# ScalarE makes a quarter of the attention messages in a graph kernel

## The chip, the cores and the metric

One Trainium2 chip, one core. The metric is the device time of one execution in microseconds. The kernel before takes 2040.49 us, the median of 3 runs (2039.88 to 2042.3).

## The reference

A graph of 3125 nodes with 256 features and 50,000 edges, sorted by their destination, goes through two layers. Each layer is a graph step and a dense step on the normalized features. The change lies in the graph step of the second layer, an attention over edges:

```
q, k, v = (x @ Wq + bq), (x @ Wk + bk), (x @ Wv + bv)      # each [n, 8 heads, 32]
scores = einsum('ehd,ehd->eh', q[src], k[dst]) / sqrt(32)
m = segment_max(scores, dst);  e = exp(scores - m[dst])
z = segment_sum(e, dst);       p = e / max(z[dst], 1e-16)
out = segment_sum(v[src] * p[:, :, None], dst)             # [n, 256]
```

Everything is computed in float32.

## The kernel before, in words

Edges are padded to 400 tiles of 128. The kernel walks tiles of edges and tiles of nodes together, in 424 steps; a step is one edge tile against one node tile. GT = 4 steps make a block g, so the second layer's pass, `attend`, has SB = 106 blocks. The chain that finds a running maximum per head works on 16 steps, 4 blocks, at a time (index q).

Per step, 512 float32 values per edge are gathered by an indirect DMA of GpSimd (L1277) into the buffer G: columns 0 to 255 hold v of the source, columns 256 to 511 hold q. G has NB = 10 blocks of 4 tiles. What happens to a block, in the order in which its data pass:

- ScalarE (`hots`, L1473 and L1476) builds the one-hot matrices `hot` of a block from the destination numbers: four instructions with Abs, one with Relu. TensorE transposes them (`transposes`, L1398) and ScalarE copies the transposes from PSUM to SBUF (`hot_turned`, L1481).
- TensorE spreads k to the edges with them (`expanded`, L1406); VectorE multiplies by q (`scored`, L1294) and sums over each head (`summed`, L1299).
- Per four blocks: TensorE transposes the scores (`turned`, L1415), VectorE scans for the running maximum (`local`, L1304 and L1305), ScalarE spreads its ends (`spreads`, L1486 and L1487), TensorE sums them per head (`ends`, L1420), VectorE scans the carries (`carried`, L1313 to L1316), TensorE returns them (`starts`, L1424), VectorE does the last scans and differences (`shifted`, L1321 to L1334), ScalarE takes the exponentials (`weights`, L1493 to L1502), TensorE transposes back (`back`, L1430) and ScalarE writes the weights p to G, columns 256 to 263 of each tile, 8 heads (`weights_back`, L1508, one instruction for a block, counted in `p_ok`).
- VectorE makes the messages of a block: v times p, all four tiles in one product of 1024 columns, in place in G (`message`, L1352, counted in `msg_ok`).
- TensorE multiplies the one-hots with messages and weights, 264 columns for each step, into one of four PSUM tiles (`aggregated`, L1445), and VectorE adds the result to the sum of its node tile (`added`, L1361). With a new maximum the sum is rescaled (`rescaled`, L1341 to L1346).

Each engine runs a list of its own, written out in order. All lists go over slots g = 0 to 112, and a slot holds work for several blocks. i is g % 4 and q is g // 4 - 1. In slot g, once the pass is full:

- VectorE: scored(g); added for step 0 of block g-7; in i=0 local, in i=1 carried; further adds; summed(g); in i=1 shifted; message(g-6); the last adds; in i=2 rescaled.
- TensorE: in i=0 turned, in i=2 back; aggregated(g-7), whose first matmul waits for `msg_ok` of this block; in i=1 starts, in i=2 factors (L1437); transposes(g+2); expanded(g+1); in i=0 ends.
- ScalarE: in i=2 weights_back for four blocks; hot_turned(g+2), which waits for the transposes of TensorE's slot g; in i=0 spreads, in i=1 weights; hots(g+3).
- GpSimd: the gathers of a block, four, as soon as the block of G is free: the sums of the block ten before have been taken.

Of the kernel before, what the change touches and what calls it, by code (L numbers as in the profile page):

```python
# [9 lines left out]
ACT = mybir.ActivationFunctionType  # L10
AX = mybir.AxisListType

P = 128
# [3 lines left out]
D = 256  # L17
# [4 lines left out]
GT = 4  # L22
# [5 lines left out]
SB = -(-STEPS // GT)  # L28
# [6 lines left out]
HEADS = 8  # L35
HD = 32
A = D + HEADS
# [8 lines left out]
def wait(e, sem, count):  # L46

    if not isinstance(count, int) or count > 0:
        e.wait_ge(sem, count)
# [1090 lines left out]
NB = 10  # L1140
# [96 lines left out]
def attend(nc, d, k):  # L1237

    with ExitStack() as ctx:
        m = Mem(nc, ctx, "att")  # L1240
        G = m.sb("G", [P, NB * GT, 2 * D])
# [15 lines left out]
        Sm = m.sem  # L1257
# [1 line left out]
        hot_ok, t_ps, t_sb, k_ps, prod_ok, part_ok = (Sm(n) for n in ("hot_ok", "t_ps", "t_sb", "k_ps", "prod_ok", "part_ok"))  # L1259
        s_ps, fr_ok, spread_ok, e_ps, carry_ok, b_ps, delta_ok, w_ok, w_ps, p_ok = (Sm(n) for n in (  # L1260
            "s_ps", "fr_ok", "spread_ok", "e_ps", "carry_ok", "b_ps", "delta_ok", "w_ok", "w_ps", "p_ok"))
        a8_done = Sm("a8_done")
        d8_ok, a8_ok, dg_ok, al_ps, scaled, msg_ok, sum_ps, acc_ok, own = (Sm(n) for n in (
            "d8_ok", "a8_ok", "dg_ok", "al_ps", "scaled", "msg_ok", "sum_ps", "acc_ok", "own"))
        acc, pen, gk = k["acc1"], k["pen"], k["gk"]
# [2 lines left out]
        MSG, SUM = 6, 7  # L1268
        SLOTS = SB + SUM
        with nc.Block() as block:  # L1270
# [11 lines left out]
            def _(e):  # L1282
# [64 lines left out]

                def message(g):
                    e.wait_ge(p_ok, g + 1)
                    p = G[:, slots(g), D:A].unsqueeze(3).to_broadcast([P, GT, HEADS, HD])  # L1350
                    v = G[:, slots(g), 0:D].rearrange("p t (h c) -> p t h c", c=HD)
                    e.tensor_tensor(v, v, p, ALU.mult).then_inc(msg_ok, 1)  # L1352

                def added(g, to, j):
# [37 lines left out]
            @block.tensor  # L1392
            def _(e):
                def transposes(g):
                    e.wait_ge(hot_ok, g + 1)
                    wait(e, t_sb, g)
                    for j in range(GT):
                        x = e.transpose(ps_t[:, j * P:(j + 1) * P], hot[:, g % 12, j, :], k["ident"][:, :])  # L1398
                    x.then_inc(t_ps, 1)

                def expanded(g):
                    to = walk_values(nc, e, k, "walk_n", g)
                    e.wait_ge(t_sb, g + 1)
                    wait(e, prod_ok, g)
                    for j in range(GT):
                        x = e.matmul(ps_k[:, j * D:(j + 1) * D], hotT[:, g % 2, j * P:(j + 1) * P], place(k["K"], to[j], D),  # L1406
                                     start=True, stop=True)
                    x.then_inc(k_ps, 1)

                def turned(q):  # L1410
                    e.wait_ge(part_ok, min(4 * q + 4, SB))
                    wait(e, delta_ok, q)
                    wait(e, scaled, 2 * (q - 1))
                    wait(e, p_ok, 4 * q)
                    e.transpose(sT, S[:, q % 2, :], k["ident"][:, :]).then_inc(s_ps, 1)  # L1415

                def ends(q):
                    e.wait_ge(spread_ok, q + 1)
                    wait(e, carry_ok, q)
                    e.matmul(eT, k["hsel"][:, :], spread[:, :, :].rearrange("p a c -> p (a c)"), start=True, stop=True).then_inc(e_ps, 1)  # L1420

                def starts(q):
                    e.wait_ge(carry_ok, q + 1)
                    e.matmul(bT, k["hselT"][:, :], gk[:, q % 2, :].rearrange("p (a c) -> p a c", a=2)[:, :, 0:SS],  # L1424
                             start=True, stop=True).then_inc(b_ps, 1)

                def back(q):
                    e.wait_ge(w_ok, q + 1)
                    wait(e, p_ok, 4 * q)
                    e.transpose(wT, W[:, :], k["ident"][:, :]).then_inc(w_ps, 1)  # L1430

                def factors(q):
                    if q > 0:
                        e.wait_ge(p_ok, min(4 * q + 4, SB))
                        e.wait_ge(dg_ok, q)
                        e.wait_ge(d8_ok, 2 * q)
                        e.matmul(aT, fh[:, :], dg[:, :], start=True, stop=True).then_inc(al_ps, 1)  # L1437

                def aggregated(g):
                    for j in range(GT):  # L1440
                        s = g * GT + j
                        if j == 0:
                            e.wait_ge(msg_ok, g + 1)
                        wait(e, acc_ok, s - 2)
                        e.matmul(ps_a[s % 4][:, 0:A], hot[:, g % 12, j, :], G[:, (g % NB) * GT + j, 0:A],  # L1445
                                 start=True, stop=True).then_inc(sum_ps, 1)

                transposes(0)
                transposes(1)
                expanded(0)  # L1450
                for g in range(SLOTS):
                    q, i, c = g // 4 - 1, g % 4, g - SUM
                    chain = 0 <= q < NQ
                    if chain and i in (0, 2):
                        (turned, None, back)[i](q)
                    if c >= 0:
                        aggregated(c)
                    if chain and 0 < i < 3:
                        (starts, factors)[i - 1](q)
                    if g + 2 < SB:  # L1460
                        transposes(g + 2)
                    if g + 1 < SB:
                        expanded(g + 1)
                    if chain and i == 0:
                        ends(q)

            @block.scalar
            def _(e):
                def hots(g):
                    wait(e, sum_ps, (g - 11) * GT)  # L1470
                    for j in range(GT):
                        s = g * GT + j
                        x = e.activation(hot[:, g % 12, j, :], k["iota"][:, 0:P], ACT.Abs, bias=k["nstep"][:, s:s + 1])  # L1473
                    x.then_inc(gap_ok, 1)
                    e.wait_ge(gap_ok, g + 1)
                    e.activation(hot[:, g % 12, :, :], hot[:, g % 12, :, :], ACT.Relu, scale=-1.0, bias=1.0).then_inc(hot_ok, 1)  # L1476

                def hot_turned(g):
                    e.wait_ge(t_ps, g + 1)
                    wait(e, k_ps, g - 1)  # L1480
                    e.activation(hotT[:, g % 2, :], ps_t[:, :], ACT.Copy).then_inc(t_sb, 1)  # L1481

                def spreads(q):
                    e.wait_ge(fr_ok, q + 1)
                    wait(e, e_ps, q)
                    e.activation(spread[:, 0, :], k["csel"][:, :], ACT.Copy, scale=F1[:, P - 1:P])  # L1486
                    e.activation(spread[:, 1, :], k["csel"][:, :], ACT.Copy, scale=R1[:, 0:1]).then_inc(spread_ok, 1)  # L1487

                def weights(q):
                    if q > 0:  # L1490
                        e.wait_ge(d8_ok, 2 * q - 1)
                        wait(e, dg_ok, q - 1)
                        e.activation(a8[:, :], d8[:, :], ACT.Exp, scale=1.0 / HD ** 0.5).then_inc(a8_ok, 1)  # L1493
                        wait(e, al_ps, q - 1)
                    e.wait_ge(delta_ok, q + 1)
                    wait(e, w_ps, q)
                    e.activation(W[:, :], dl[:, :], ACT.Exp, scale=1.0 / HD ** 0.5).then_inc(w_ok, 1)
                    if q > 0:
                        e.wait_ge(a8_ok, q)
                        e.activation(b8[:, :], a8[:, :], ACT.Copy, bias=-1.0).then_inc(a8_done, 1)  # L1500
                        e.wait_ge(a8_done, q)
                        e.activation(dg[:, :], k["ident"][0:HEADS, 0:HEADS], ACT.Copy, scale=b8[:, 0:1]).then_inc(dg_ok, 1)  # L1502

                def weights_back(q):
                    e.wait_ge(w_ps, q + 1)
                    for g in blocks_of(q):
                        c = g % 4 * 32
                        e.activation(G[:, slots(g), D:A], wT[:, c:c + 32].rearrange("p (t h) -> p t h", h=HEADS), ACT.Copy).then_inc(p_ok, 1)  # L1508

                for g in range(3):  # L1510
                    hots(g)
                hot_turned(0)
                hot_turned(1)
                for g in range(SLOTS):
                    q, i = g // 4 - 1, g % 4
                    chain = 0 <= q < NQ
                    if chain and i == 2:
                        weights_back(q)
                    if g + 2 < SB:
                        hot_turned(g + 2)  # L1520
                    if chain and i < 2:
                        (spreads, weights)[i](q)
                    if g + 3 < SB:
                        hots(g + 3)

            @block.sync
            def _(e):
# [612 lines left out]
```

## Time and profile before

| | |
|---|---|
| profiled execution, its own time | 2043.35 us |
| its span | 2041.6 us |
| mean granted TensorE clock | 0.92 |
| TensorE matmul busy | 1648.0 us (81%) |
| VectorE busy | 1547.8 us (76%) |
| GpSimd busy | 1192.1 us (58%) |
| ScalarE busy | 1081.9 us (53%) |
| the second layer's pass (`attend`), from the first one-hot to the last add | 1050.9 to 1717.8 us |

The profile is one execution as the hardware recorded it. PE is TensorE, PEld its weight loads, DVE is VectorE, ACT is ScalarE, POOL is GpSimd; L1352 is line 1352 of the kernel. Busy time is given per engine; "idle before" is the time in which an engine stood still ahead of an instruction, and the releaser is the instruction for which it waited. x8 behind an instruction in a timeline means eight of it in a row as one row; a float32 matmul is recorded as two. The granted clock is a share of 2.4 GHz: 1.00 is 2.4 GHz and 0.50 is 1.2 GHz.

### The profile page before, as it was taken

Reading aid. Unit: us, or ns where it says so; the run is one execution under the profiler, and the core shown is the slowest. Engines: PE = TensorE matmul, PEld = TensorE weight load, DVE = VectorE, ACT = ScalarE, POOL = GpSimd, SP = SyncE. Lnnn points to the kernel's source line nnn. Section 1 sums busy time; section 2 is a strip of 40 time slices with the busy share of each in tenths; the row PEclk is TensorE's granted clock in tenths of the full one; section 3 lists DMA queues with packets and bytes.
Section 4 is the critical chain, followed back from the end, with each engine's and each line's share of the span. In section 5 each row is a group of like instructions: output and inputs, shape, how many; then the busy total and the mean of one; then the engine's idle time right before and its main releaser. Section 6 shows DMA issues by size and latency. Waiting matters only on the chain. (4 is left out here: it accounts for less than half of the span.)

```text
span 2041.6 us, 37101 instructions
## 1 busy us (share of the span) xinstructions
PE 1648.0 (81%) x8728; PEld 1337.8 (66%) x8729; DVE 1547.8 (76%) x3830; ACT 1081.9 (53%) x3883; POOL 1192.1 (58%) x1235
## 2 busy tenths in 40 slices
PE   1687999999999999946977877777777774779996
PEld 0466877878878888823545656556556552679996
DVE  4636888999989998777457999999999998632221
ACT  0136888888888888523135444444444430534443
POOL 0008887788877888100037776777777752056774
PEclk9557999999999999967988999999999997589998
DMA  3035555555555555100346666666666663448885
GB/s 93 26 114 161 152 157 150 156 154 162 156 153 153 152 164 153 35 31 0 137 134 201 187 179 181 174 176 172 176 176 176 176 168 124 143 132 200 207 206 107
DMA packets 123048, 298.80 MB, mean 146 GB/s; under 512 B 19927, under 2 KB 46966, under 8 KB 122742
## 3 DMA queue, kind: packets, MB, share of 16 engines
q0 software_dynamic: 76672, 229.81, 41.4%
q1 hardware_dynamic: 45078, 66.86, 10.2%
q8 instruction: 54, 0.88, 0.2%
q14 instruction: 124, 1.02, 0.2%
q10 hardware_dynamic: 1120, 0.23, 0.1%
HBM read 267.57 MB, written 30.20 MB: 146 GB/s over the span
## 5 line engine op out<-in xcount | busy, mean ns | idle before, releaser
L1277 POOL DMA_INDIRECT att_G<-vq,k_src_s x424 | 456.8, 1077 | 257.5 <-issue 113.0
L665 POOL DMA_INDIRECT edges_G<-tab,k_src_i x400 | 402.6, 1006 | 242.9 <-SPq L648 131.6
L1445 PE MATMUL att_ps_a<-att_G,k_X 128*128 128x264 f32 x848 | 223.0, 408 | 78.5 <-DVE att_G L1352 78.5
L796 PE MATMUL edges_ps_a<-edges_ring,edges_hot 128*128 x848 | 255.9, 383 | 2.2 <-DVE edges_hot L609 2.2
L1445 PEld LDWEIGHTS att_ps_a<-att_G,k_X 128*128 128x128 f32 x848 | 157.5, 195 | 122.4 <-DVE att_G L1352 96.3
L1406 PE MATMUL att_ps_k<-l_K,att_hotT 128*128 x848 | 210.7, 392 | 26.6 <-ACT att_hotT L1481 15.2
L797 PE MATMUL edges_ps_a<-edges_ring,edges_hot 128*128 x848 | 207.2, 326 | 0.0
L1481 ACT ACTIVATE att_hotT<-att_ps_t 128x512 f32<-128x512 f32 x106 | 63.3, 597 | 265.2 <-PE att_ps_t L1398 265.2
L742 DVE TENSOR_TENSOR l_acc<-l_acc,edges_ps_a 128x256 f32 x424 | 174.8, 412 | 36.9 <-PE edges_ps_a L797 31.7
L1406 PEld LDWEIGHTS att_ps_k<-l_K,att_hotT 128*128 128x128 f32 x848 | 155.9, 194 | 56.0 <-issue 38.0
L1361 DVE TENSOR_TENSOR l_acc<-l_acc,att_ps_a 128x264 f32 x424 | 177.6, 419 | 19.3 <-DVE l_acc L1361 12.8
L796 PEld LDWEIGHTS edges_ps_a<-edges_ring,edges_hot 128*128 128x128 f32 x848 | 148.6, 190 | 57.1 <-issue 56.8
L797 PEld LDWEIGHTS edges_ps_a<-edges_ring,edges_hot 128*128 128x128 f32 x848 | 161.4, 190 | 22.0
L891 ACT ACTIVATE edges_ring<-edges_G,edges_enr 128x192 f32<-128x192 f32 x400 | 147.8, 440 | 0.2
L1294 DVE TENSOR_TENSOR att_G<-att_G,att_ps_k 128x1024 f32<-128x1024 f32 x106 | 128.7, 1214 | 20.3 <-DMA att_G<-vq,k_src_s 8.2
L1999 DVE TENSOR_TENSOR experts_y<-experts_ps_y,l_b 128x256 f32<-128x256 f32 x56 | 23.8, 425 | 152.9 <-PE experts_ps_y L1964 115.4
L1473 ACT ACTIVATE k_X<-k_iota,l_nstep 128x128 f32<-128x128 f32 x424 | 133.9, 388 | 9.1 <-PEq L123 9.1
L884 ACT ACTIVATE edges_ew<-edges_ex,edges_rz 128x64 f32<-128x64 f32 x400 | 106.4, 336 | 55.3 <-DVE edges_rz L699 54.7
L900 ACT ACTIVATE edges_ring<-edges_ps_p,edges_rr 128x64 f32<-128x64 f32 x600 | 134.2, 342 | 0.0
L1352 DVE TENSOR_TENSOR att_G<-att_G 128x1024 f32<-128x1024 f32 x106 | 128.5, 1213 | 0.0
L1299 DVE TENSOR_REDUCE att_S<-att_G 128x32 f32<-128x1024 f32 x106 | 128.2, 1210 | 0.3
L811 PE MATMUL edges_ps_x<-edges_XT,l_WH 128*128 128x512 f32 x200 | 114.0, 653 | 8.6 <-ACT edges_XT L862 5.2
(369 smaller groups left out, 3646.5 us busy)
## 6 DMA issues: line engine op xcount, KB each, us to landing
l_acc<-in_W SPq DMA_DIRECT2D x56, 512.0 KB, 4.5
att_G<-vq,k_src_s POOLq DMA_INDIRECT x424, 3.7
tab<-nodes_row SPq DMA_DIRECT2D x25, 256.0 KB, 2.0
edges_G<-tab,k_src_i POOLq DMA_INDIRECT x400, 3.7
vq<-qkv_row SPq DMA_DIRECT2D x25, 256.0 KB, 2.0
l_W<-in_W SPq DMA_DIRECT2D x1, 4096.0 KB
k_X<-in_x SPq DMA_DIRECT2D x1, 3200.0 KB
xs<-k_X SPq DMA_DIRECT2D x1, 3200.0 KB, 11.8
```

The lines of the kernel that those rows point to most:

```text
L665: e.indirect_dma_start(out=G[:, b, j, :], out_offset=None, in_=d["tab0"], in_offset=bass.IndirectOffsetOnAxis(ap=cols(k["src_i"], g * GT + ...
L742: e.tensor_tensor(place(acc, n, D), place(acc, n, D), ps_a[j][:, 0:D], ALU.add).then_inc(acc_ok, 1)
L796: e.matmul(ps_a[j][:, 0:D], hot[:, b % 2, j, :], cols(flat, slot, D), start=True, stop=False)
L797: e.matmul(ps_a[j][:, 64:D], hot[:, b % 2, j, :], cols(flat[:, D:RING * RW], slot, 192), start=False, stop=True).then_inc(sum_ps, 1)
L891: x = e.activation(ring[:, b * GT + t, D:RW], G[:, b % GB, t, 256:448], ACT.Identity, scale=enr[:, b % 2, t:t + 1])
L900: x = e.activation(slot_v(b)[:, t, c, :], four(ps_p[b % 2])[:, t, 64:128], ACT.Identity, scale=rr[:, b % 2, t, c:c + 1])
L1277: e.indirect_dma_start(out=G[:, (g % NB) * GT + j, :], out_offset=None, in_=d["vq"], in_offset=bass.IndirectOffsetOnAxis(ap=k["src_s"][:, ...
L1294: e.tensor_tensor(q, q, ps_k[:, :].rearrange("p (t c) -> p t c", t=GT), ALU.mult).then_inc(prod_ok, 1)
L1361: e.tensor_tensor(a, a, ps_a[s % 4][:, 0:A], ALU.add).then_inc(acc_ok, 1)
L1406: x = e.matmul(ps_k[:, j * D:(j + 1) * D], hotT[:, g % 2, j * P:(j + 1) * P], place(k["K"], to[j], D), start=True, stop=True)
L1445: e.matmul(ps_a[s % 4][:, 0:A], hot[:, g % 12, j, :], G[:, (g % NB) * GT + j, 0:A], start=True, stop=True).then_inc(sum_ps, 1)
L1473: x = e.activation(hot[:, g % 12, j, :], k["iota"][:, 0:P], ACT.Abs, bias=k["nstep"][:, s:s + 1])
```

## The change

ScalarE gets a new function, `first_message(g)`: it makes the messages of the first of the four tiles of block g, by eight copies, one for each head, 32 columns each, in place in G, each scaled by the weight of this edge and head (one value for each partition, from column 256 + h of the tile). The last counts in a new semaphore, `first_ok`. It stands at the end of ScalarE's slot g, for block g-6. VectorE's `message` covers tiles 1 to 3, 768 columns. TensorE's `aggregated` waits, ahead of the first matmul of a block, for `msg_ok` and for `first_ok` of that block. Nothing else is changed.

```diff
@@ -1259,7 +1259,7 @@
         hot_ok, t_ps, t_sb, k_ps, prod_ok, part_ok = (Sm(n) for n in ("hot_ok", "t_ps", "t_sb", "k_ps", "prod_ok", "part_ok"))
         s_ps, fr_ok, spread_ok, e_ps, carry_ok, b_ps, delta_ok, w_ok, w_ps, p_ok = (Sm(n) for n in (
             "s_ps", "fr_ok", "spread_ok", "e_ps", "carry_ok", "b_ps", "delta_ok", "w_ok", "w_ps", "p_ok"))
-        a8_done = Sm("a8_done")
+        a8_done, first_ok = Sm("a8_done"), Sm("first_ok")
         d8_ok, a8_ok, dg_ok, al_ps, scaled, msg_ok, sum_ps, acc_ok, own = (Sm(n) for n in (
             "d8_ok", "a8_ok", "dg_ok", "al_ps", "scaled", "msg_ok", "sum_ps", "acc_ok", "own"))
         acc, pen, gk = k["acc1"], k["pen"], k["gk"]
@@ -1347,8 +1347,9 @@
 
                 def message(g):
                     e.wait_ge(p_ok, g + 1)
-                    p = G[:, slots(g), D:A].unsqueeze(3).to_broadcast([P, GT, HEADS, HD])
-                    v = G[:, slots(g), 0:D].rearrange("p t (h c) -> p t h c", c=HD)
+                    rest = slice((g % NB) * GT + 1, (g % NB) * GT + GT)
+                    p = G[:, rest, D:A].unsqueeze(3).to_broadcast([P, GT - 1, HEADS, HD])
+                    v = G[:, rest, 0:D].rearrange("p t (h c) -> p t h c", c=HD)
                     e.tensor_tensor(v, v, p, ALU.mult).then_inc(msg_ok, 1)
 
                 def added(g, to, j):
@@ -1441,6 +1442,7 @@
                         s = g * GT + j
                         if j == 0:
                             e.wait_ge(msg_ok, g + 1)
+                            e.wait_ge(first_ok, g + 1)
                         wait(e, acc_ok, s - 2)
                         e.matmul(ps_a[s % 4][:, 0:A], hot[:, g % 12, j, :], G[:, (g % NB) * GT + j, 0:A],
                                  start=True, stop=True).then_inc(sum_ps, 1)
@@ -1507,6 +1509,14 @@
                         c = g % 4 * 32
                         e.activation(G[:, slots(g), D:A], wT[:, c:c + 32].rearrange("p (t h) -> p t h", h=HEADS), ACT.Copy).then_inc(p_ok, 1)
 
+                def first_message(g):
+                    e.wait_ge(p_ok, g + 1)
+                    t = (g % NB) * GT
+                    for h in range(HEADS):
+                        v = G[:, t, h * HD:(h + 1) * HD]
+                        x = e.activation(v, v, ACT.Copy, scale=G[:, t, D + h:D + h + 1])
+                    x.then_inc(first_ok, 1)
+
                 for g in range(3):
                     hots(g)
                 hot_turned(0)
@@ -1522,6 +1532,8 @@
                         (spreads, weights)[i](q)
                     if g + 3 < SB:
                         hots(g + 3)
+                    if 0 <= g - MSG < SB:
+                        first_message(g - MSG)
 
             @block.sync
             def _(e):
```

## Rows read from the trace of the kernel before

**Rows 1.** Windows (busy time of each engine, then TensorE's granted clock, DMA share, GB/s).
```profile
1320.00:1440.00 120.00, 93.74 (x440) 71.22 (x440) 115.00 (x216) 56.88 (x171) 89.13 (x81) 1.00 0.62 177
```

**Rows 2.** Waits from 1100 to 1700 us: who waits for whom, us in total, times, longest.
```profile
ACT att_hotT L1481 <- PE att_ps_t L1398: 246.7, 96, 4.0
```

**Rows 3.** Timeline of PE: start us, duration us, instruction, idle before and its releaser.
```profile
1416.43 2.05 PE L1445 MATMUL att_ps_a<-att_G,k_X 128*128 128x264 f32 x8 [1.72 <-DVE att_G L1352]
...
1422.58 0.33 PE L1430 MATMUL att_ps_s<-k_ident,att_W 128*128 128x128 f32 x1 [1.33 <-ACT att_W L1497]
1423.51 2.05 PE L1445 MATMUL att_ps_a<-att_G,k_X 128*128 128x264 f32 x8 [0.61 <-DVE att_G L1352]
...
1425.80 0.65 PE L1398 MATMUL att_ps_t<-k_ident,k_X 128*128 128x128 f32 x4
1426.30 1.89 PE L1406 MATMUL att_ps_k<-l_K,att_hotT 128*128 x8
1428.03 1.95 PE L1445 MATMUL att_ps_a<-att_G,k_X 128*128 128x264 f32 x8
1429.81 0.60 PE L1398 MATMUL att_ps_t<-k_ident,k_X 128*128 128x128 f32 x4
...
1433.98 2.06 PE L1445 MATMUL att_ps_a<-att_G,k_X 128*128 128x264 f32 x8 [0.66 <-DVE att_G L1352]
1435.88 0.60 PE L1398 MATMUL att_ps_t<-k_ident,k_X 128*128 128x128 f32 x4
...
1440.65 2.05 PE L1445 MATMUL att_ps_a<-att_G,k_X 128*128 128x264 f32 x8 [1.72 <-DVE att_G L1352]
```

**Rows 4.** Timeline of ACT over the same round.
```profile
1421.96 0.20 ACT L1493 ACTIVATE att_a<-att_d 8x1 f32<-8x1 f32 x1 [1.81 <-DVE att_d L1329]
1422.21 0.31 ACT L1497 ACTIVATE att_W<-att_dl 128x128 f32<-128x128 f32 x1
...
1424.15 0.63 ACT L1476 ACTIVATE k_X<-k_X 128x512 f32<-128x512 f32 x1
1424.68 0.44 ACT L1508 ACTIVATE att_G<-att_ps_s 128x32 f32<-128x32 f32 x4
1426.49 0.60 ACT L1481 ACTIVATE att_hotT<-att_ps_t 128x512 f32<-128x512 f32 x1 [1.37 <-PE att_ps_t L1398]
...
1428.29 0.63 ACT L1476 ACTIVATE k_X<-k_X 128x512 f32<-128x512 f32 x1
...
1437.71 0.31 ACT L1486 ACTIVATE att_spread<-l_csel,att_F 128x16 f32<-128x16 f32 x1 [0.59 <-DVE att_R L1305]
...
1438.12 1.26 ACT L1473 ACTIVATE k_X<-k_iota,l_nstep 128x128 f32<-128x128 f32 x4
```

**Rows 5.** Timeline of DVE in the slot that starts at 1416.63 us.
```profile
1417.76 0.42 DVE L1361 TENSOR_TENSOR l_acc<-l_acc,att_ps_a 128x264 f32 x1
...
1421.73 0.20 DVE L1329 TENSOR_SCALAR att_d<-l_gk,att_R 8x1 f32<-8x1 f32 x1
```

**Rows 6.** Timeline of all engines in the drain, where DVE waits for PE.
```profile
1700.24 2.05 PE L1445 MATMUL att_ps_a<-att_G,k_X 128*128 128x264 f32 x8 [1.35 <-DVE att_G L1352]
1701.14 0.43 DVE L1361 TENSOR_TENSOR l_acc<-l_acc,att_ps_a 128x264 f32 x1 [0.62 <-PE att_ps_a L1445]
```

**Rows 7.** Groups of instructions of DVE: line, shapes, count, busy us, mean ns, idle before.
```profile
L1352 DVE TENSOR_TENSOR att_G<-att_G 128x1024 f32<-128x1024 f32 x106 | 128.5, 1213 | 0.0
```

**Rows 8.** Timeline of ACT in the first layer's pass.
```profile
506.08 1.06 ACT L884 ACTIVATE edges_ew<-edges_ex,edges_rz 128x64 f32<-128x64 f32 x4 [0.69 <-DVE edges_rz L699]
```

**Rows 9.** Timeline of PE in the drain of the second layer's pass.
```profile
1705.13 0.33 PE L1430 MATMUL att_ps_s<-k_ident,att_W 128*128 128x128 f32 x1 [2.51 <-ACT att_W L1497]
1706.07 3.73 PE L1445 MATMUL att_ps_a<-att_G,k_X 128*128 128x264 f32 x8 [0.61 <-DVE att_G L1352]
...
1714.21 2.05 PE L1445 MATMUL att_ps_a<-att_G,k_X 128*128 128x264 f32 x8 [2.13 <-DVE att_G L1352]
```

**Rows 10.** Windows within the slow L1445 of the drain.
```profile
1706.50:1709.50 3.00, 3.00 (x8) 2.05 (x7) 1.58 (x3) 0.00 (x0) 0.00 (x0) 0.50 0.03 5
```

## The prediction

> **What bounds the kernel now.** I read three views in this order. The windows view [rows 1] shows, in the middle of the second layer's pass, VectorE (DVE) busy for 115.00 of 120 us, TensorE (PE) for 93.74, GpSimd for 89.13 and ScalarE (ACT) for 56.88, with the granted clock of TensorE at 1.00. So the pass goes by VectorE, and ScalarE looks half free. The waits [rows 2] say what ScalarE waits for: 246.7 us in 96 waits before L1481, always for TensorE's transposes at L1398. The timelines give the order inside. The pass repeats every four blocks (i = 0, 1, 2, 3 of the slot number g % 4); from one first matmul of L1445 in slot i=1 to the next it is 1440.65 - 1416.43 = 24.22 us [rows 3]. I write A0 to A3 for the starts of L1445 in the four slots (1433.98, 1416.43, 1423.51, 1428.03) and T0 to T3 for the ends of the transposes of L1398 in the same slots.
>
> **What is removed.** The product of L1352 falls from 1024 to 768 columns. 1024 columns take 1213 ns [rows 7], 264 columns 0.42 us [rows 5]: (1.213 - 0.42) / 760 is 1.04 ns a column, so 256 columns are 0.27 us a block and 28 us over 106 blocks. That is all the change can give back, and only where VectorE stays the bound.
>
> **What is added.** Eight ScalarE copies of 32 columns, each with a scale read per partition. The nearest rows: four such copies of 64 columns take 1.06 us with 336 ns for one, so one starts every 0.24 us [rows 8]; L1486, of 16 columns with such a scale, takes 0.31 us, and it and its like, L1487, fill the time from 1437.71 to 1438.12, 0.21 us each [rows 4]. Between the two I take 0.216 us a copy, and 0.31 for the last: 7 x 0.216 + 0.31 = 1.82 us a block. Lower bound: L1508 copies 32 columns without such a scale, four in 0.44 us [rows 4], which is some 0.08 us a copy and 0.89 us for eight. Upper bound: 8 x 0.24 + 0.1 = 2.0 us. The copies themselves are 106 x 1.8 = 190 us of ScalarE, which has the room in sum (56.88 of 120 us busy). What decides is where they stand.
>
> **The added wait closes a loop.** In slot g ScalarE runs in order: the copy of the transposes (L1481), which waits for TensorE's transposes of the same slot, then the one-hots (L1473, L1476), then the new copies for block g-6. TensorE in slot g+1 starts L1445 for block g-6, which now waits for those copies (first_ok), and only behind it in its queue stand the transposes of slot g+1, for which ScalarE waits in its turn. The copies' own wait, for the weights (p_ok), costs nothing: L1508 stands earlier in the same list. Behind the waiting L1445 stand also starts or factors and L1406, for which VectorE's L1294 waits. So each slot must hold, one after the other: L1445 to the end of the transposes, L1481, one-hots, eight copies, L1445. Before the change L1445 waited only for VectorE, and ScalarE's list hung off the side. Nothing in this loop lies beside other work, so I add it up, slot by slot, with a handover from ScalarE to TensorE of 0.06 us (L1497 ends at 1422.52 [rows 4], L1430 starts at 1422.58 [rows 3]); copies and handover are 1.88 us.
>
> - A2 to A3: A2 to T2 1423.51 to 1426.45, 2.94 [rows 3]; to L1481 0.04, L1481 to L1476 1426.49 to 1428.29, 1.80; from L1476 to the next instruction 1424.15 to 1424.68, 0.53 [rows 4]; 1.88. Sum 7.19 us.
> - A3 to A0: 1428.03 to 1430.41, 2.38 [rows 3]; 0.03; 1.79 (as in slot 2); 0.53; 1.88. Sum 6.61 us.
> - A0 to A1: 1433.98 to 1436.48, 2.50 [rows 3]; 0.04; 1.80 and the pair L1486, L1487 0.41 [rows 4]; 0.53; 1.88. Sum 7.16 us. Their wait for VectorE's scans hides: VectorE has idle time by then.
> - A1 to A2: here ScalarE also waits for VectorE's L1329. The first add follows A1 by 1701.14 - 1700.24 = 0.90 us where VectorE is free [rows 6]; from this add to L1329 it is 1421.73 - 1417.76 = 3.97 [rows 5]; to L1493 0.23, from L1493 to the end of the one-hots 1421.96 to 1424.68, 2.72 [rows 4]; 1.88. Sum 9.70 us.
>
> Together 30.66 us for four blocks in place of 24.22, 6.44 more. The loop is closed in the slots that have both transposes and a message: g = 6 to 103, 98 slots, 24.5 rounds. 24.5 x 6.44 = 158 us. In the last slots, without transposes, six messages gain 0.27 us each and in the two slots i=1 the copies end some 1.2 us after the message (L1493 to L1473 0.9 and 1.82, against 0.5 and 0.95 for VectorE behind L1329): +1 us. VectorE's 0.27 us a block now only lengthens its idle time; GpSimd, at 89 of 120 us, has more time than before.
>
> **TensorE's clock.** The loop makes TensorE wait longer. At 2.4 GHz the gap before A2 is 3.6 us: L1430 can run when L1497 is through, at A1 + 5.7, and ends at A1 + 6.0. Before A3 it is 2.5 us: the last matmuls behind T2 end 1.73 us after it (1426.30 + 1.89 [rows 3]) and A3 is at T2 + 4.25. Before A1 it is 2.2 to 2.6, before A0 1.2 to 2.2, by how soon L1406 starts. What such gaps do is seen in the drain: after gaps of 2.51 and 0.61 us around one short matmul, L1445 took 3.73 us in place of 2.05, after a gap of 2.13 it took 2.05 [rows 9]; the granted clock in the slow one was 0.50, that is 1.2 GHz [rows 10]. A drop costs 3.73 - 2.05 = 1.7 us in the loop; between none and four drops a round the cost is 0 to 6.8 us. The gap before A2 is beyond what dropped, two others (2.5 and 2.2 to 2.6) lie between what dropped and what did not: I take two drops a round, 3.4 us, 24.5 x 3.4 = 83 us. In sentences that the sum does not need: the Trainium skill, "TensorE: Matmul & The Clock Gate", section "HAM oscillation — how this bites in real kernels", tells of bursts of matmuls between waits where the gate throttles in every wait and every next burst starts at half rate. Taken as such here it would be four drops, 167 us and not 83; this trace holds 1.00 with waits of 1.72 us in each round [rows 1, 3], which bears it out for the long gap alone.
>
> **The sum.** 2041.6 + 158 + 83 + 1 = 2284 us of span. The profiled execution's own time, 2043.35, is 1.75 over its span, and the median of the runs, 2040.49, is 0.14% under that: 2282 us.
>
> **Rivals.**
> - *Loop without clock cost* (16%). TensorE stays at 2.4 GHz because the gaps are too short. For it: 2.13 us did not drop. Against it: the 3.6 us gap. 2041.6 + 159, then as above: 2199 us.
> - *A drop in every gap* (10%). 24.5 x 6.8 = 167 in place of 83: 2366 us. For it: slow matmuls lengthen the round; against it: after a slow stretch the gap before the next burst is no longer than before, and two of the gaps are of a length that the trace shows without a drop.
> - *Cheap copies* (8%). At L1508's pace eight take 0.89 us, the round is 26.9 us, 24.5 x 2.7 = 67 and no drops: some 2108 us. Against it: L1486 and L884 with the same kind of scale pay 0.21 to 0.24.
> - *ScalarE's idle time hides the copies* (4%), the other side: faster. If the loop had room, VectorE would remain the bound with 28 us less: 2012 us. For it: ScalarE waits 246.7 us for TensorE [rows 2], more than the 190 us of copies. It decides only if the loop with the copies stays under VectorE's round: the loop without them is 30.66 - 4 x 1.88 = 23.1 us, so they may take no more than about 0.2 us a block, and this idle time is itself part of the loop, the stretch in which TensorE does its share.
>
> The forecast, with one to three drops a round, has the remaining 62%; its own range is 2235 to 2330. The range leaves out the last two rivals and most of the second, with its 10%, reaches down to the first: 2195 to 2360. About 0.2% is what a measurement of this kernel can tell from no change. The faster rival's 4% divide into 0.03 for faster and 0.01 for within; all else, 0.96, is slower.
>
> **What would show it.** In the changed profile: a round of 33 to 35 us in the pass; ScalarE's new copies (eight of 128x32, some 300 ns, 0.22 apart) named as what L1445 waits for, and no longer L1352; VectorE near 65 to 70% busy in the pass; L1481 following the transposes within 0.05 us and the copies following L1476 without a gap; A1 to A2 the longest slot; stretches of granted clock 0.50 about twice a round. Wrong would be: VectorE still over 90% busy; waits of L1445 on L1352; the copies closer than 0.15 us; the clock at 1.00 throughout or 0.50 in each slot.

## The result

The changed kernel takes 2258.38 us (median of 4 runs, 2253.12 to 2263.41), the kernel before, run beside it, 2041.39 us: a ratio of 1.1059, 95% interval 1.1041 to 1.1076. The prediction was 2282 us. The profiled execution has a span of 2254.3 us, 212.7 more than before; the second layer's pass, 666.9 us before, now runs from 1048.7 to 1932.0 us, 883.2 us, so the whole loss lies in it. In the changed kernel L1352 has become L1353 (VectorE's product), L1445 is L1447, L1398 is L1399, L1481 is L1483, L1493 is L1495, L1508 is L1510; the new copies are L1517.

The page of the changed kernel, busy time, granted clock and five of the groups (busy us, mean ns, idle before and its releaser):

```profile
PE 1707.8 (76%) x8728; PEld 1383.3 (61%) x8729; DVE 1530.6 (68%) x3830; ACT 1260.0 (56%) x4731; POOL 1160.0 (51%) x1235
...
PEclk9559999999999997889899889888999888569999
...
L1277 POOL DMA_INDIRECT att_G<-vq,k_src_s x424 | 422.3, 996 | 505.6 <-PE att_ps_a L1447 311.5
...
L1447 PE MATMUL att_ps_a<-att_G,k_X 128*128 128x264 f32 x848 | 277.1, 483 | 274.2 <-issue 267.1
...
L1362 DVE TENSOR_TENSOR l_acc<-l_acc,att_ps_a 128x264 f32 x424 | 179.5, 423 | 231.0 <-PE att_ps_a L1447 215.3
L1483 ACT ACTIVATE att_hotT<-att_ps_t 128x512 f32<-128x512 f32 x106 | 63.3, 597 | 351.9 <-PE att_ps_t L1399 351.9
...
L1517 ACT ACTIVATE att_G<-att_G 128x32 f32<-128x32 f32 x848 | 189.3, 305 | 0.0
```

ScalarE has 190 us of copies, as intended, and yet stands idle ahead of L1483 for longer than before (351.9 us in all, against 265.2), not shorter. VectorE, which stood idle for 19.3 us ahead of its adds (L1361, now L1362) in the whole pass, now does so for 231.0 us. Both wait for TensorE, and TensorE waits 274.2 us ahead of L1447. Everyone waits for someone else: a loop. GpSimd, behind them all, waits 311.5 us for free blocks.

The windows view in the middle of the pass (as [rows 1]: PE, PEld, DVE, ACT, POOL busy, then the granted clock):

```profile
1320.00:1440.00 120.00, 78.21 (x335) 59.76 (x333) 82.54 (x161) 66.55 (x243) 60.05 (x62) 0.91 0.48 134
1440.00:1560.00 120.00, 80.46 (x302) 60.98 (x303) 78.28 (x150) 63.54 (x236) 56.61 (x55) 0.85 0.44 122
1560.00:1680.00 120.00, 77.92 (x338) 59.56 (x337) 84.82 (x166) 69.31 (x256) 61.78 (x63) 0.93 0.47 134
1680.00:1800.00 120.00, 77.67 (x317) 59.67 (x317) 80.37 (x154) 64.12 (x236) 56.93 (x58) 0.89 0.46 130
```

VectorE is down from 115.00 of 120 us [rows 1] to 81.5 on average. No engine is busy for more than 71% of a stretch, and the clock, 1.00 before, has a mean of 0.895.

The order inside a round, in the timeline of TensorE: first a round at full clock, up to the slow L1447 at 1411.67, then one with slow stretches (start us, duration us):

```profile
1388.21 2.02 PE L1447 MATMUL att_ps_a<-att_G,k_X 128*128 128x264 f32 x8 [2.52 <-issue]
1390.07 0.60 PE L1399 MATMUL att_ps_t<-k_ident,k_X 128*128 128x128 f32 x4
...
1394.92 2.02 PE L1447 MATMUL att_ps_a<-att_G,k_X 128*128 128x264 f32 x8 [2.41 <-issue]
...
1402.02 2.02 PE L1447 MATMUL att_ps_a<-att_G,k_X 128*128 128x264 f32 x8 [2.76 <-issue]
...
1407.68 0.33 PE L1431 MATMUL att_ps_s<-k_ident,att_W 128*128 128x128 f32 x1 [1.00 <-ACT att_W L1499]
1411.67 3.86 PE L1447 MATMUL att_ps_a<-att_G,k_X 128*128 128x264 f32 x8 [3.66 <-issue]
...
1502.50 3.70 PE L1447 MATMUL att_ps_a<-att_G,k_X 128*128 128x264 f32 x8 [2.76 <-issue]
...
1512.92 3.62 PE L1447 MATMUL att_ps_a<-att_G,k_X 128*128 128x264 f32 x8 [3.67 <-issue]
...
1521.68 2.60 PE L1447 MATMUL att_ps_a<-att_G,k_X 128*128 128x264 f32 x8 [2.52 <-issue]
1524.08 1.06 PE L1399 MATMUL att_ps_t<-k_ident,k_X 128*128 128x128 f32 x4
...
1529.39 2.02 PE L1447 MATMUL att_ps_a<-att_G,k_X 128*128 128x264 f32 x8 [1.74 <-issue]
...
1536.49 3.71 PE L1447 MATMUL att_ps_a<-att_G,k_X 128*128 128x264 f32 x8 [2.76 <-issue]
```

and in that of ScalarE:

```profile
1390.70 0.60 ACT L1483 ACTIVATE att_hotT<-att_ps_t 128x512 f32<-128x512 f32 x1 [2.59 <-PE att_ps_t L1399]
...
1392.49 0.63 ACT L1478 ACTIVATE k_X<-k_X 128x512 f32<-128x512 f32 x1
1393.03 1.79 ACT L1517 ACTIVATE att_G<-att_G 128x32 f32<-128x32 f32 x8
1397.41 0.60 ACT L1483 ACTIVATE att_hotT<-att_ps_t 128x512 f32<-128x512 f32 x1 [2.59 <-PE att_ps_t L1399]
...
1407.07 0.20 ACT L1495 ACTIVATE att_a<-att_d 8x1 f32<-8x1 f32 x1 [1.48 <-DVE att_d L1329]
...
1508.32 0.20 ACT L1495 ACTIVATE att_a<-att_d 8x1 f32<-8x1 f32 x1 [0.56 <-DVE att_d L1329]
```

Follow one turn of the loop: the transposes end at 1390.67, L1483 starts at 1390.70, the copies run from 1393.03 to 1394.82, and L1447 starts at 1394.92. The profile calls the idle time before L1447 "issue" and not "ACT L1517". That the copies end each of these gaps is seen by laying the two timelines side by side: in 100 of the 106 blocks L1447 starts 0.10 us after the last copy of its block. The other thing it waits for, VectorE's product, had been made well before. This is the product of the block whose L1447 starts at 1394.92:

```profile
1390.90 0.95 DVE L1353 TENSOR_TENSOR att_G<-att_G 128x768 f32<-128x768 f32 x1
```

It ends 3.07 us ahead of that L1447, and in every other slot of the loop the product ends at least 1.2 us ahead.

### The profile page after: what moved, and what is told of

Same layout as the page of the kernel before. It is cut to its first block and busy times, and to the rows that moved or that the text cites. A ratio compares the mean times of both kernels' runs of the same rounds, so it can differ in the third digit from the quotient of the medians.

```text
span 2254.3 us, 37950 instructions
## 1 busy us (share of the span) xinstructions
PE 1707.8 (76%) x8728; PEld 1383.3 (61%) x8729; DVE 1530.6 (68%) x3830; ACT 1260.0 (56%) x4731; POOL 1160.0 (51%) x1235
## 5 line engine op out<-in xcount | busy, mean ns | idle before, releaser
L1277 POOL DMA_INDIRECT att_G<-vq,k_src_s x424 | 422.3, 996 | 505.6 <-PE att_ps_a L1447 311.5
L1447 PE MATMUL att_ps_a<-att_G,k_X 128*128 128x264 f32 x848 | 277.1, 483 | 274.2 <-issue 267.1
L1447 PEld LDWEIGHTS att_ps_a<-att_G,k_X 128*128 128x128 f32 x848 | 189.2, 234 | 335.1 <-issue 294.1
L1362 DVE TENSOR_TENSOR l_acc<-l_acc,att_ps_a 128x264 f32 x424 | 179.5, 423 | 231.0 <-PE att_ps_a L1447 215.3
L1483 ACT ACTIVATE att_hotT<-att_ps_t 128x512 f32<-128x512 f32 x106 | 63.3, 597 | 351.9 <-PE att_ps_t L1399 351.9
L1407 PE MATMUL att_ps_k<-l_K,att_hotT 128*128 x848 | 216.0, 400 | 8.9 <-DVE att_G L1294 8.8
L1517 ACT ACTIVATE att_G<-att_G 128x32 f32<-128x32 f32 x848 | 189.3, 305 | 0.0
L1407 PEld LDWEIGHTS att_ps_k<-l_K,att_hotT 128*128 128x128 f32 x848 | 165.7, 206 | 30.5 <-issue 10.3
L1299 DVE TENSOR_REDUCE att_S<-att_G 128x32 f32<-128x1024 f32 x106 | 128.6, 1213 | 0.3
L2011 DVE TENSOR_TENSOR experts_y<-experts_ps_y,l_b 128x256 f32<-128x256 f32 x56 | 23.8, 425 | 151.9 <-PE experts_ps_y L1976 141.0
```

The lines of the kernel that those rows point to most:

```text
L1277: e.indirect_dma_start(out=G[:, (g % NB) * GT + j, :], out_offset=None, in_=d["vq"], in_offset=bass.IndirectOffsetOnAxis(ap=k["src_s"][:, ...
L1362: e.tensor_tensor(a, a, ps_a[s % 4][:, 0:A], ALU.add).then_inc(acc_ok, 1)
L1517: x = e.activation(v, v, ACT.Copy, scale=G[:, t, D + h:D + h + 1])
```

## The experiments

In what follows a round is four blocks, from one first matmul of L1445 (or its like) in a slot i=1 to the next, over the first 24 such rounds of the pass. Before it is 24.00 us on average (mostly 23.9, some 24.2 and more), in the changed kernel 32.71, with single rounds of 30.63 up to 34.73; only the last of the 24, which has a slot without transposes, is shorter (28.98). (32.71 - 24.00) x 24.5 = 213 us, of the 216 by which the pass has grown.

### The copies at the head of ScalarE's slot

```diff
                     if chain and i == 2:
                         weights_back(q)
+                    if 0 <= g - MSG < SB:
+                        first_message(g - MSG)
                     if g + 2 < SB:
                         hot_turned(g + 2)
...
                     if g + 3 < SB:
                         hots(g + 3)
-                    if 0 <= g - MSG < SB:
-                        first_message(g - MSG)
```

> The same eight copies for the same block, but at the head of ScalarE's slot, before it waits for the transposes, and not at its end. Loop theory: the copies now lie in the time in which ScalarE waited for TensorE and are out of the loop; VectorE is the bound again with 0.27 us less a block, so a round of four blocks takes 23.1 to 23.5 us and the whole 2012 to 2020 us, with a granted clock of 1.00 in the pass. Rival (the copies cost by their sum on ScalarE, or by reading and writing G beside VectorE, wherever they stand): 2200 us or more, as in the changed kernel.

Measured: 2013.94 us, a ratio to before of 0.987 (0.9853 to 0.9886). The windows view of this kernel:

```profile
1320.00:1440.00 120.00, 98.57 (x463) 75.44 (x464) 114.99 (x226) 94.88 (x354) 87.25 (x84) 1.00 0.65 184
```

Two of its waits, from 1100 to 1680 us (us in total, times, longest):

```profile
ACT att_hotT L1483 <- PE att_ps_t L1399: 66.1, 51, 2.0
PE att_ps_a L1447 <- DVE att_G L1353: 53.6, 70, 1.7
```

The same copies, the same semaphores, the same wait: 244 us less. VectorE is the bound again (114.99 of 120), TensorE waits for VectorE's product as it did before, and what ScalarE waits for the transposes has fallen from 246.7 us [rows 2] to 66.1: here the copies do lie in its idle time. Most rounds take 22.8 us. Of what was expected, the clock came out a little lower: 1.00 in this stretch, but 0.97 and 0.95 in the next two of 120 us.

### The copies ahead of the one-hots

```diff
+                    if 0 <= g - MSG < SB:
+                        first_message(g - MSG)
                     if g + 3 < SB:
                         hots(g + 3)
-                    if 0 <= g - MSG < SB:
-                        first_message(g - MSG)
```

> The copies stand between the copy of the transposes and the one-hots. Loop theory: the one-hots, 1.8 us, leave the way from the transposes to L1445, the copies stay in it. In the slots i=0, 2, 3 the loop is then some 5.3 us, shorter than VectorE's slot; in i=1 the copies still come behind VectorE's last scans and end about 1.5 us after its message. A round of 23.8 to 24.5 us, 2030 to 2050 us. Rival (cost by sum on ScalarE): as the changed kernel, about 2258 us.

Measured: 2046.44 us, 1.0029 (1.0016 to 1.0042). The loop is still the bound: L1447 starts 0.10 us after the last copy in 95 of 106 blocks, and most rounds take 23.8 to 24.1 us, 1.0 us more than with the copies at the head of the slot. Behind the transposes, but without the one-hots between, the loop takes about as long as VectorE did before the change. So it is the whole way from the transposes to L1447 that counts, not the copies alone.

### Four copies in place of eight

```diff
-                    for h in range(HEADS):
+                    for h in range(HEADS // 2):
                         v = G[:, t, h * HD:(h + 1) * HD]
```

> Four copies in place of eight at the same place (the first tile's heads 4 to 7 stay without their weight). Loop theory: a block's loop is 4 x 0.216 = 0.86 us shorter, a round at full clock 30.65 - 3.5 = 27.2 us, with one or two slow stretches up to 29; whole time 2115 to 2160 us. Rival (the extra wait itself, a handover between engines, makes the loss, whatever it waits for): near 2258 us.

Measured: 2136.66 us, 1.0478 (1.046 to 1.0495). The rounds at full clock take 27.25 us, against 30.65 with eight copies: 3.4 us for sixteen copies, 0.21 us each. The loss goes by the copies' time; a mere handover would have cost the same with four. The whole time lies in the expected range.

### The gaps of TensorE filled

```diff
+                def filler(n, c):
+                    e.wait_ge(acc_ok, c * GT + 2)
+                    for _ in range(n):
+                        e.transpose(ps_a[0][:, 0:P], k["iota"][:, 0:P], k["ident"][:, :])
...
                         (turned, None, back)[i](q)
+                    if chain and i == 2 and c > 0 and g + 2 < SB:
+                        filler(18, c - 1)
...
                         ends(q)
+                    if c >= 0 and g + 2 < SB:
+                        filler(5 if i == 1 else 12, c)
```

> The changed kernel with spare transposes on TensorE in its gaps (12 in each slot, 5 in i=1 and 18 more after the transpose back; results go to a PSUM tile that is free then and are overwritten). They end before L1445 may start, so they cost nothing themselves. Clock theory: the granted clock is 1.00 throughout the pass, every round takes 30.6 to 30.8 us, the whole 2195 to 2205 us: the slow stretches cost some 55 us of the 217. Rival (slow stretches are hidden beside ScalarE's part of the loop): 2250 us or more.

Measured: 2204.62 us, 1.0809 (1.0791 to 1.0828), 54 us less than the changed kernel. Its windows view:

```profile
1320.00:1440.00 120.00, 98.15 (x579) 81.77 (x580) 87.25 (x170) 69.54 (x255) 59.12 (x62) 1.00 0.49 137
1440.00:1560.00 120.00, 96.56 (x573) 80.56 (x572) 85.89 (x168) 69.74 (x258) 59.42 (x62) 1.00 0.49 138
```

Its timeline of TensorE, the first matmuls of five slots:

```profile
1504.13 2.02 PE L1447 MATMUL att_ps_a<-att_G,k_X 128*128 128x264 f32 x8 [1.30 <-issue]
...
1513.80 2.02 PE L1447 MATMUL att_ps_a<-att_G,k_X 128*128 128x264 f32 x8 [1.70 <-issue]
...
1520.97 2.02 PE L1447 MATMUL att_ps_a<-att_G,k_X 128*128 128x264 f32 x8 [1.22 <-issue]
...
1527.69 2.02 PE L1447 MATMUL att_ps_a<-att_G,k_X 128*128 128x264 f32 x8 [1.11 <-issue]
...
1534.80 0.46 PE L1447 MATMUL att_ps_a<-att_G,k_X 128*128 128x264 f32 x1 [1.31 <-issue]
```

The clock stays at 1.00, each of these L1447 takes 2.02 us and the round shown 30.67 us (30.53 on average over the 24, the shorter last one included). TensorE does more work and the kernel is faster. This parts the loss: 164 us (2204.6 - 2041.0) is the loop at full clock, 54 us the stretches of half clock.

### The shorter product alone

```diff
                         if j == 0:
                             e.wait_ge(msg_ok, g + 1)
-                            e.wait_ge(first_ok, g + 1)
...
-                    if 0 <= g - MSG < SB:
-                        first_message(g - MSG)
```

> VectorE's half of the change alone: its product covers tiles 1 to 3, ScalarE has no copies and TensorE no further wait (the first tile of each block stays without its weight). It gives what the shorter product can bring at most. Theory: VectorE is the bound, 106 x 0.27 = 28 us, 2010 to 2016 us, as much as with the copies at the head of ScalarE's slot (2014). Rival (VectorE's end hangs on TensorE as well, so that only a part arrives): 2020 to 2030 us.

Measured: 2014.91 us, 0.9865 (0.984 to 0.9889). This is all that VectorE's part can give, 28 us, and the kernel with the copies at the head of the slot (2013.94) has all of it. There ScalarE's copies cost nothing.

### Copies of the same kind, for which nobody waits

```diff
-                            e.wait_ge(first_ok, g + 1)
...
                 def first_message(g):
-                    e.wait_ge(p_ok, g + 1)
-                    t = (g % NB) * GT
+                    wait(e, loose_ok, g)
                     for h in range(HEADS):
-                        v = G[:, t, h * HD:(h + 1) * HD]
-                        x = e.activation(v, v, ACT.Copy, scale=G[:, t, D + h:D + h + 1])
-                    x.then_inc(first_ok, 1)
+                        x = e.activation(loose[:, h * HD:(h + 1) * HD], k["iota"][:, h * HD:(h + 1) * HD], ACT.Copy, scale=k["iota"][:, h:h + 1])
+                    x.then_inc(loose_ok, 1)
```

> Eight copies of 32 columns with a scale per partition at the changed kernel's place, the end of ScalarE's slot, but of constant data into a buffer of their own, and TensorE doesn't wait for them (the first tile of each block stays without its weight). The same ScalarE time in the same place in its list, without the wait. Loop theory: 2012 to 2020 us, since it is the wait that closes the loop. Rival (ScalarE's list in itself became too long, so that the copy of the transposes comes late and TensorE waits for that): over 2100 us.

Measured: 2035.3 us, 0.9965 (0.9951 to 0.9979). Neither number: without the wait most of the loss is gone (2258 to 2035), but 20 us remain against the shorter product alone. The waits of this kernel from 1100 to 1650 us have two lines (L1439 is the matmul of `factors`, L1437 before):

```profile
PEld att_ps_s L1439 <- ACT att_G L1510: 34.7, 23, 2.0
PE att_ps_s L1439 <- ACT att_G L1510: 21.3, 19, 1.6
```

In the kernel before, from 1100 to 1700 us, the first of them is

```profile
PEld att_ps_s L1437 <- ACT att_G L1508: 7.2, 21, 0.3
```

L1510 is the return of the weights for four blocks, at the head of ScalarE's slot i=2. The copies at the end of slot i=1 stand ahead of it. The prediction had no term for what the copies delay there.

### The loose copies behind the return of the weights

```diff
                     if chain and i == 2:
                         weights_back(q)
+                        if 0 <= g - 1 - MSG < SB:
+                            first_message(g - 1 - MSG)
...
-                    if 0 <= g - MSG < SB:
+                    if 0 <= g - MSG < SB and not (chain and i == 1):
                         first_message(g - MSG)
```

> As the loose copies (2035 us), but in slots i=1 they stand behind the return of the weights (L1510) of the next slot and no longer ahead of it; nothing else is moved (again the first tile of each block stays without its weight). Theory: what remained of the loss there, 20 us against the shorter product alone, was the weights of four blocks coming 1.8 us later, for which the matmul of factors waited 34.7 us in all; with them first the time is 2012 to 2020 us. Rival (ScalarE's list is too long in sum, or its accesses slow others): 2030 us or more.

Measured: 2016.62 us, 0.9887 (0.9871 to 0.9904). The wait of `factors` for the weights, again from 1100 to 1650 us, is back at

```profile
PEld att_ps_s L1439 <- ACT att_G L1510: 4.8, 14, 0.3
```

and the loss is gone: the ratio can't be told from the 0.9865 (0.984 to 0.9889) of the shorter product alone, and a round is back from 23.80 to 23.03 us on average, where the shorter product alone has 23.06. Moved in one slot of four, copies for which nobody waits cost 19 us less (16 by the ratios to the kernel before, which was measured anew beside each): it is what stands behind an instruction in its engine's list that pays for it.

### Twelve copies, and sixteen

With the copies at the head of the slot, ScalarE takes heads 0 to 2 of all four tiles and VectorE heads 3 to 7, 640 columns; then heads 0 to 3 and 512 columns (each 3 becomes a 4).

```diff
-                    rest = slice((g % NB) * GT + 1, (g % NB) * GT + GT)
-                    p = G[:, rest, D:A].unsqueeze(3).to_broadcast([P, GT - 1, HEADS, HD])
-                    v = G[:, rest, 0:D].rearrange("p t (h c) -> p t h c", c=HD)
+                    p = G[:, slots(g), D + 3:A].unsqueeze(3).to_broadcast([P, GT, HEADS - 3, HD])
+                    v = G[:, slots(g), 3 * HD:D].rearrange("p t (h c) -> p t h c", c=HD)
...
-                    t = (g % NB) * GT
-                    for h in range(HEADS):
-                        v = G[:, t, h * HD:(h + 1) * HD]
-                        x = e.activation(v, v, ACT.Copy, scale=G[:, t, D + h:D + h + 1])
+                    for j in range(GT):
+                        t = (g % NB) * GT + j
+                        for h in range(3):
+                            v = G[:, t, h * HD:(h + 1) * HD]
+                            x = e.activation(v, v, ACT.Copy, scale=G[:, t, D + h:D + h + 1])
```

> The copies at the head of the slot as in the faster version, but twelve of them: heads 0 to 2 of all four tiles by ScalarE, heads 3 to 7 (640 columns) by VectorE. If VectorE alone is the bound: 106 x 0.13 = 14 us less than 2014, 2000 us. The rival, which I hold for likelier: ScalarE's own list takes 4.5 us of a slot now and gets 0.9 longer, 5.4 us of 5.7, and in slots i=1 and i=2, where it waits for VectorE, it has no room: 2015 to 2050 us, with ScalarE over 90% busy.

Measured: 1995.41 us, 0.9777 (0.9746 to 0.9808): the fastest kernel of the study, 1.9 to 2.5% under the one before. The rival that I held for likelier is wrong; the windows view of this kernel shows ScalarE over 90% busy, as it said, but VectorE still a little ahead of it (114.63 against 112.82), and most rounds are 22.24 us.

```profile
1320.00:1440.00 120.00, 103.78 (x474) 75.57 (x474) 114.63 (x233) 112.82 (x442) 87.26 (x88) 1.00 0.67 190
```

> Half of every message by ScalarE: heads 0 to 3 of all four tiles in sixteen copies at the head of its slot, 512 columns for VectorE. With twelve, ScalarE is busy for 112 of 120 us and VectorE for 115, in rounds of some 22 us. Theory: ScalarE's 21 us a round grow by 16 x 0.216 = 3.5 to 24.5 and it becomes the bound; 24.5 rounds x 2 us or more over the twelve: 2045 to 2080 us. Rival (there is still room in ScalarE's list, and VectorE remains the bound): 1980 to 1990 us.

Measured: 2041.55 us, 1.0018 (1.0 to 1.0036), a little under the expected 2045 to 2080, with the expected bound:

```profile
1320.00:1440.00 120.00, 95.89 (x440) 70.42 (x440) 104.02 (x215) 119.16 (x486) 75.54 (x79) 1.00 0.62 174
```

ScalarE is busy for 119.16 of 120 us, a round is 24.22 us. So the engine's sum does bind, at sixteen copies; with eight it was far from binding.

## Why the prediction was right, and where it was not

**The loop.** Its slots at full clock, as summed and as measured (the first three from the changed kernel's timeline above, the last from the kernel with filled gaps):

| | summed | measured |
|---|---|---|
| A3 to A0 | 6.61 | 1394.92 - 1388.21 = 6.71 |
| A0 to A1 | 7.16 | 1402.02 - 1394.92 = 7.10 |
| A1 to A2 | 9.70 | 1411.67 - 1402.02 = 9.65 |
| A2 to A3 | 7.19 | 1520.97 - 1513.80 = 7.17 |
| round | 30.66 | 30.63 |

Eight copies were taken at 1.82 us and took 1.79; the handover was taken at 0.06 and took 0.10. One copy takes 305 ns; the pace by the experiment with four is 0.21 us. In sentences by themselves: the Trainium skill, "ScalarE: Activation LUTs", section "What ACT_TABLE_LOAD costs", gives an ACTIVATE 186 ns and 0.833 ns a column, 93 ns more for an operand read per partition, and 93 ns of overlap with the next: 306 ns and a pace of 0.21 us for 32 columns. The trace agrees. It says why the same 256 columns that cost VectorE 0.27 us cost ScalarE 1.8: nearly all of it is fixed cost, paid eight times.

**VectorE's product.** 1213 ns [rows 7] have become 949 in the changed kernel, 0.264 us against the 0.27 worked out; the 28 us are what the shorter product alone gives.

**The round before.** The round of 24.22 us [rows 3] was one of the longer; the mean is 24.00. This term made the loss 0.22 x 24.5 = 5 us too small: 159 us were forecast for the loop and the last slots together, and the kernel with filled gaps has 164.

**The clock: the term that was mis-sized.** I took two drops a round at 1.7 us, 3.4 us. Measured are 32.71 - 30.53 = 2.2 us a round, or 54 us in all by the filled gaps, where I had 83. The number of drops was right: the trace's record of the clock has 47 stretches at 0.50 in the 24 rounds, 2.0 a round. In part this was luck. The rule was to count gaps by their length, and three of the four came out longer than forecast: 2.41 us before A0 (forecast 1.2 to 2.2), 2.76 before A1 (2.2 to 2.6), 3.66 before A2 (3.6); the one before A3 was 2.52 (2.5). Gaps of the same length came with a drop in one round and without in another, so that single rounds have one, two or three drops. The price was too high: 2.2 x 24 / 47 is 1.1 us a drop and not 1.7. It ranges from nothing to 2.5 us. This drop was free, as A2 followed A1 by 9.66 us all the same:

```profile
1371.38 2.49 PE L1447 MATMUL att_ps_a<-att_G,k_X 128*128 128x264 f32 x8 [2.76 <-issue]
...
1381.04 2.02 PE L1447 MATMUL att_ps_a<-att_G,k_X 128*128 128x264 f32 x8 [3.31 <-issue]
```

The one at 1411.67 was the dearest: the next L1447 starts 9.68 us after it, at 1421.35, in place of 7.17. The round from 1502.50 to 1536.49 has three slow L1447 and takes 33.99 us, 3.3 more than at full clock; at 1.7 each it would be 5.1. By slots:

- A2 to A3 grew from 7.17 to 8.76 us: here the drop costs 1.6, near the price assumed.
- A1 to A2 grew from 9.65 to 10.42: 0.8. In this slot the loop doesn't run over the whole of L1447 and the transposes but over VectorE's adds and scans; L1495 starts 5.05 us after A1 at full clock and 5.82 after it in the slow round. The transposes came late beside it, hidden.
- A3 to A0 grew from 6.71 to 7.71: 1.0, since the clock fell only in the middle of L1447.

The rest of the slow time falls in gaps or on the last matmuls of a slot (L1407), which end here well ahead of the next L1447. The price was read where L1445 alone lay on the path [rows 9]; in the loop the other branches beside it had to be asked as well. A drop in every gap, the second rival, would have given 2366 us; the gaps of 2.41 and 2.76 us ahead of 1394.92 and 1402.02 are without one. In sentences by themselves: the Trainium skill, "TensorE: Matmul & The Clock Gate", section "HAM oscillation — how this bites in real kernels", has waits of about 3 to 5 us in its example; four drops here were the prediction's reading of it, since only the gap before A2 is as long. For that gap the trace agrees: each one of 3.66 or 3.67 us in the pass was followed by a slow L1447 (2.02 us at full clock, 3.4 to 3.9 there).

Together: 83 - 54 = 29 us too much for the clock and 5 us too little for the loop give the 24 us by which the forecast's 241 us (2282 - 2041) lie over the 217 measured.

**Left out.** The prediction asked what the copies wait for, and not what stands behind them in ScalarE's list: the return of the weights at the head of slot i=2. In the changed kernel this costs nothing that the sum lacks (A1 to A2 took 9.65 us at full clock, 9.70 summed). With the wait of L1447 taken away it costs 16 to 19 us: the first version of the loose copies showed it, the second undid it.

**The marks.** Rounds of 33 to 35 us: 17 of 24, the others shorter, mean 32.7. Half clock about twice a round: 2.0 times. VectorE 65 to 70% busy: 65 to 71. The copies named as what L1447 waits for: not so, the profile says "issue". A1 to A2 the longest slot: yes.

**The rivals.** Without clock cost (2199 us): this is the kernel with filled gaps, 2204.6. Hidden copies (2012 us): not at this place, but 2013.9 once the copies stand ahead of ScalarE's wait. The rival had the right size and the wrong place. Cheap copies (2108 us): eight took 1.79 us and not 0.89.

## What to carry to other kernels

Idle time of an engine is room only for work that can stand ahead of what ends the idle time. Before adding to an in-order list, write down what the engine waits for at that point, who waits for what is added, and whether the two are the same engine; if so, add up the loop and compare it with the present round. The same change cost 217 us with its eight copies behind a wait and gained 27 with them ahead of it. Once they are in the right place, the split between two engines is worth a sweep: eight, twelve and sixteen copies gave 2014, 1995 and 2042 us.

## What the runs showed of the hardware

- Spare matmuls in TensorE's gaps, whose results nobody reads, made the kernel 54 us faster, by keeping the granted clock at 1.00 where it had been 0.895 (1320 to 1800 us).
- Gaps of 2.4 to 2.8 us were followed by full clock at 1394.92 and 1402.02, by a slow L1447 at 1502.50 and by one that slowed down on its way at 1521.68. So such a gap alone doesn't say what follows, and what decides it stays open here; a gap of 3.66 or 3.67 us with one short matmul ahead of it was followed by a slow L1447 each time.
- A stretch of half clock cost this kernel from nothing (1371.38) to 2.5 us (1411.67), 1.1 us on average, by what else lay beside the slow matmuls.
- ScalarE's copies and VectorE's product can work on the same block of G at the same time without slowing the product. In the changed kernel they seldom meet (5 of 106 blocks), but with the copies ahead of the one-hots 78 of the 106 products ran beside copies of their own block, for 54 us in all. A product of 768 columns takes 948 ns there and 947 with no copies at all; a copy takes 308 ns there and 305 in the changed kernel.
